# A recommendation tower in four units: two pairs of unit 1 go to other banks, and the last unit's tower work is cut and placed anew

### Which function is being tuned?

```python
e = stack([tbl_f[ids[:, f]] for f in range(32)], axis=1)    # (2048, 32, 64), float32
gram = einsum('bnd,bmd->bnm', e, e)
z = gram[:, rows, cols]                 # rows, cols = triu_indices(32, k=1): 496 products
h = concatenate([z, dense_ctx], axis=1)                     # (2048, 512)
h = maximum(h @ W_top1 + b_top1, 0)                         # 512 -> 512
h = maximum(h @ W_top2 + b_top2, 0)                         # 512 -> 256
y = h @ W_top3                                              # 256 -> 1
```

### Which lines change?

In unit 1, pairs 4 and 5 are selected in front too, in the two banks of the turns (`gat_ps`), between and behind the chunks of unit 0's second round; the waits for the banks are moved accordingly, VectorE's share of the Gram copies stands one pair later, and the gathers tied to chunks get other numbers. In the last unit, one whole layer-1 block of unit 2 stands before each chunk of the first round, and half of a layer-2 output stands behind each chunk of the second. The last half's rows of quarters 2 and 3 are sent from ScalarE's queue, those of quarters 0 and 1 from SyncE's.

```diff
@@ -41,15 +41,15 @@
 MOVES = 3 * Q
 
 NEAR_SPACERS, SPACERS = 1, 3
-NEAR_SPACED = range(48, 62)
+NEAR_SPACED = range(48, 63)
 
 BEHIND = {48: (0, 0, 0), 50: (0, 0, 1), 52: (0, 0, 2), 54: (0, 0, 3),
-          56: (0, 1, 0), 58: (0, 1, 1), 60: (0, 1, 2), 62: (0, 1, 3),
-          90: (1, 0, 0), 92: (1, 0, 1), 94: (1, 0, 2), 96: (1, 0, 3),
-          102: (1, 1, 0), 103: (1, 1, 1), 105: (1, 1, 2), 106: (1, 1, 3),
-          139: (2, 0, 0), 141: (2, 0, 1), 143: (2, 0, 2), 145: (2, 0, 3),
-          151: (2, 1, 0), 152: (2, 1, 1), 154: (2, 1, 2), 155: (2, 1, 3),
-          189: (3, 0, 0), 190: (3, 0, 1), 191: (3, 0, 2)}
+          57: (0, 1, 0), 59: (0, 1, 1), 61: (0, 1, 2), 63: (0, 1, 3),
+          87: (1, 0, 0), 89: (1, 0, 1), 91: (1, 0, 2), 93: (1, 0, 3),
+          99: (1, 1, 0), 100: (1, 1, 1), 102: (1, 1, 2), 103: (1, 1, 3),
+          137: (2, 0, 0), 139: (2, 0, 1), 141: (2, 0, 2), 143: (2, 0, 3),
+          149: (2, 1, 0), 150: (2, 1, 1), 152: (2, 1, 2), 153: (2, 1, 3),
+          187: (3, 0, 0), 189: (3, 0, 1), 191: (3, 0, 2)}
 
 
 def sel_no(u, g):
@@ -152,6 +152,7 @@
         gram_full = sem("gram_full")
         gram_emptied = sem("gram_emptied")
         products_out = sem("products_out")
+        last_rows_out = sem("last_rows_out")
         z_in = [sem(f"z_in{b}") for b in range(2)]
         h1_full = sem("h1_full")
         h1_ready = sem("h1_ready")
@@ -163,7 +164,24 @@
 
         def sel_bank(u, g):
 
-            return tower_ps[:, g - 2, :] if u == 1 and g in (2, 3) else sel_ps[:, sel_no(u, g) % 2, :]
+
+            if u == 1 and g in (2, 3):
+                return tower_ps[:, g - 2, :]
+            if u == 1 and g in (4, 5):
+                return gat_ps[:, g - 4, :]
+            return sel_ps[:, sel_no(u, g) % 2, :]
+
+        def rows_out(queue, done, u, s, of, to):
+
+            g = products[u][0:FIELDS * G_PITCH, :].rearrange("(n t) x -> n t x", t=G_PITCH)
+            half = FIELDS // 2
+            low, high = slice(32 * s, 32 * s + half), slice(32 * s + half, 32 * s + 32)
+            queue.dma_start(g[0:half, 1:FIELDS, to], gram_sb[low, 1:FIELDS, of]).then_inc(done, 16)
+            queue.dma_start(g[half:, half + 1:FIELDS, to], gram_sb[high, half + 1:FIELDS, of]).then_inc(done, 16)
+            queue.dma_start(g[half:, FIELDS:FIELDS + half - 1, to], gram_sb[high, 0:half - 1, of]).then_inc(done, 16)
+
+        def round_rows_out(queue, done, r, s):
+            rows_out(queue, done, LAST, s, slice(64 * r, 64 * r + 64), slice(HALF * r + 64 * s, HALF * r + 64 * s + 64))
 
         block = ctx.enter_context(nc.Block())
 
@@ -183,17 +201,6 @@
                              ids_scratch[u, WIDE * w:WIDE * w + WIDE, :].partition_broadcast(P))\
                   .then_inc(wide_in[w], 16)
 
-            def rows_out(u, s, of, to):
-
-                g = products[u][0:FIELDS * G_PITCH, :].rearrange("(n t) x -> n t x", t=G_PITCH)
-                half = FIELDS // 2
-                low, high = slice(32 * s, 32 * s + half), slice(32 * s + half, 32 * s + 32)
-                sp.dma_start(g[0:half, 1:FIELDS, to], gram_sb[low, 1:FIELDS, of]).then_inc(products_out, 16)
-                sp.dma_start(g[half:, half + 1:FIELDS, to], gram_sb[high, half + 1:FIELDS, of])\
-                  .then_inc(products_out, 16)
-                sp.dma_start(g[half:, FIELDS:FIELDS + half - 1, to], gram_sb[high, 0:half - 1, of])\
-                  .then_inc(products_out, 16)
-
             def rows_back(v):
 
                 u, x0, width = PASSES[v]
@@ -201,7 +208,11 @@
                 if v > 0:
                     sp.wait_ge(h1_full, J1 * min(v, LAST))
                 sp.dma_start(z[P - CTX:P, Q - 1, at], ctx_t[:, UNIT * u + x0:UNIT * u + x0 + width]).then_inc(z_in[v % 2], 16)
-                sp.wait_ge(products_out, 16 * MOVES * (v + 1))
+                if v <= LAST:
+                    sp.wait_ge(products_out, 16 * MOVES * (v + 1))
+                else:
+                    sp.wait_ge(products_out, 16 * (MOVES * v + MOVES // 2))
+                    sp.wait_ge(last_rows_out, 16 * (MOVES // 2))
                 for q in range(Q):
                     diagonals = products[u][q + 1:q + 1 + FIELDS * (G_PITCH + 1), at]\
                         .rearrange("(n t) x -> n t x", t=G_PITCH + 1)[:, 0:4 * Q:4, :]
@@ -243,7 +254,7 @@
                     load_wide(u + 1, w)
                 sp.wait_ge(gram_emptied, 2 * emptied_no(u + 1, 0, 0))
                 for s in range(Q):
-                    rows_out(u, s, slice(0, P), slice(P * s, P * s + P))
+                    rows_out(sp, products_out, u, s, slice(0, P), slice(P * s, P * s + P))
                 rows_back(u)
                 if u > 0:
                     store(u - 1)
@@ -252,8 +263,9 @@
                     sp.wait_ge(gram_emptied, 2 * emptied_no(LAST, 1, 0))
                 else:
                     sp.wait_ge(gram_emptied, 2 * emptied_no(LAST + 1, 0, 0))
-                for s in range(Q):
-                    rows_out(LAST, s, slice(64 * r, 64 * r + 64), slice(HALF * r + 64 * s, HALF * r + 64 * s + 64))
+
+                for s in range(Q if r == 0 else Q // 2):
+                    round_rows_out(sp, products_out, r, s)
                 rows_back(LAST + r)
             store(LAST - 1)
             store(LAST)
@@ -389,15 +401,11 @@
                     act.wait_ge(w_in, 16 * 5)
                 else:
                     layer1(u - 1, 0)
-                    if u < LAST:
-                        layer1(u - 1, 1)
+                    layer1(u - 1, 1)
                 gram(u, 0, 0, (0, 1))
                 if u > 0:
-                    if u < LAST:
-                        layer1(u - 1, 2)
-                        layer1(u - 1, 3)
-                    else:
-                        layer1(u - 1, 1)
+                    layer1(u - 1, 2)
+                    layer1(u - 1, 3)
                 if u == 0:
                     for x in range(N_TURNS):
                         gathered(u, 1, x)
@@ -405,12 +413,15 @@
                 if u > 0:
                     for x in range(N_TURNS):
                         gathered(u, 1, x)
-                if u == LAST:
-                    layer1(u - 1, 2)
                 gram(u, 1, 0, (0, 1) if u < LAST else (0,))
                 if u == LAST:
-                    layer1(u - 1, 3)
+                    layer2(u - 1, (0,))
                     gram(u, 1, 1, (0,))
+                    layer2(u - 1, (1,))
+                    act.wait_ge(gram_emptied, 2 * emptied_no(LAST + 1, 0, 0))
+                    round_rows_out(act, last_rows_out, 1, 2)
+                    layer3(u - 1)
+                    round_rows_out(act, last_rows_out, 1, 3)
                 else:
                     if u > 0:
                         layer2(u - 1, (0,))
@@ -420,8 +431,6 @@
                     if u > 0:
                         layer2(u - 1, (1,))
                     selected(u + 1, 1)
-            layer2(LAST - 1)
-            layer3(LAST - 1)
             for v in (LAST, LAST + 1):
                 for j in range(J1):
                     layer1(v, j)
@@ -482,7 +491,7 @@
             for u in range(1, UNITS):
                 for g in range(N_PAIRS):
                     one_hots(u, g, 0)
-                    if u == 1 and g == 4:
+                    if u == 1 and g == 5:
                         gram(0, 1, 1, (0, 1))
                     one_hots(u, g, 1)
                     if u > 1 and g == 2:
@@ -495,7 +504,9 @@
             def select(u, g, parts=(0, 1)):
                 n = sel_no(u, g)
                 if u == 1 and g in (4, 5) and parts[0] == 0:
-                    pe.wait_ge(sel_emptied, n - 3)
+                    pe.wait_ge(gat_emptied, gat_no(0, 1, N_TURNS - 1) + 1)
+                elif u == 1 and g in (6, 7) and parts[0] == 0:
+                    pe.wait_ge(sel_emptied, n - 5)
                 elif n >= 2 and parts[0] == 0 and not (u == 1 and g in (2, 3)):
                     pe.wait_ge(sel_emptied, n - 1)
                 if u == 0:
@@ -518,7 +529,9 @@
 
             def turn(u, r, x):
                 n = gat_no(u, r, x)
-                if n >= 2:
+                if u == 1 and r == 0 and x < 2:
+                    pe.wait_ge(sel_emptied, sel_no(1, 5 if n % 2 == 1 else 4) + 1)
+                elif n >= 2:
                     pe.wait_ge(gat_emptied, n - 1)
                 pe.wait_ge(rows_in[r][x], 16 * 2 * len(GROUPS[x]) * (u + 1))
                 for at, k in enumerate(GROUPS[x]):
@@ -579,7 +592,7 @@
             select(0, 1)
             pe.wait_ge(ident_ready, 1)
             for u in range(UNITS):
-                for g in range(4 if u == 1 else 2, N_PAIRS):
+                for g in range(6 if u == 1 else 2, N_PAIRS):
                     select(u, g)
                     if g == 2 and u > 1:
                         layer3(u - 2)
@@ -595,9 +608,16 @@
                             turn(0, 1, 2)
                         select(1, c // 2, (c % 2,))
                         gram(0, 0, c)
```

(34 more changed lines are left out.)

### What does the profiler show before the change?

One profiled execution on the slowest core, in us unless ns is written; L12 is line 12 of the kernel. 1 busy time (PEld: TensorE's weight loads), 2 busy tenths in 40 slices (PEclk: granted clock), 3 DMA queues, 4 the chain that ended last, 5 costly groups with the idle time before them and its releaser, 6 DMA issues.

```text
span 426.9 us, 15066 instructions
## 1 busy us (share of the span) xinstructions
PE 384.3 (90%) x6516; PEld 216.1 (51%) x6516; DVE 230.6 (54%) x717; ACT 166.6 (39%) x264; POOL 277.2 (65%) x748
## 2 busy tenths in 40 slices
PE   0677868999959999999999999999999999888998
PEld 0343434555535555555545555566445554555576
DVE  2999999863445987006258987007158982001000
ACT  4347576322128425230354425230354425131222
POOL 6888889854548888556578988555588988300000
PEclk9999999999997999999999999999999999999999
DMA  5953941300107781100077721011077111034510
GB/s 178 381 156 100 302 119 38 73 19 15 20 18 140 161 267 44 20 18 17 17 139 154 227 69 47 16 21 18 18 148 170 28 21 23 14 56 97 96 49 0
DMA packets 38236, 37.51 MB, mean 88 GB/s; under 512 B 13781, under 2 KB 26903, under 8 KB 38042
## 3 DMA queue, kind: packets, MB, share of 16 engines
q1 hardware_dynamic: 31594, 29.04, 27.0%
q0 software_dynamic: 6144, 6.30, 7.2%
q10 hardware_dynamic: 432, 1.21, 0.8%
HBM read 28.45 MB, written 8.09 MB: 86 GB/s over the span
## 4 chain that ended last, share of the span: by engine, by line
PE 76%; DVE 14%; issue 4%; ACT 3%; DMA 2%; DVEq 0%
PE sel_ps L511 40%; PE tower_ps L555 13%; DVE onehot L458 10%; PE gram_ps L540 10%; PE tower_ps L565 6%; PE gat_ps L525 3%; PE tower_ps L511 3%; DVE tabs L446 2%; ACT vecs L321 2%; PE tower_ps L574 2%; DVE work L441 2%; DMA ids_wide<-ids_scratch 1%; DMA ids_scratch<-sel_f 1%; DMA sel_ids<-in_ids_sel_dram 1%; ACT tabs L314 0%
## 5 line engine op out<-in xcount | busy, mean ns | idle before, releaser
L458 DVE TENSOR_SCALAR onehot<-ids_wide,row_ids 128x512 bf16<-128x512 f16 x688 | 202.0, 365 | 99.1 <-PE sel_ps L511 80.5
L511 PE MATMUL sel_ps<-onehot,tabs 128*64 128x512 bf16 x1968 | 224.9, 385 | 31.7 <-DVE onehot L458 16.2
L284 POOL DMA_INDIRECT rows<-in_tbl_dram,gat_ids x192 | 195.2, 1017 | 75.7 <-PE gram_ps L540 54.8
L511 PEld LDWEIGHTS sel_ps<-onehot,tabs 128*64 128x64 bf16 x1968 | 117.7, 111 | 133.6 <-issue 36.5
L321 ACT COPY vecs<-sel_ps 64x256 f32<-64x256 f32 x152 | 92.1, 606 | 102.7 <-PE sel_ps L511 58.4
L280 POOL MEMSET spare<- 128x1 f32 x548 | 81.8, 149 | 20.6
L555 PE MATMUL tower_ps<-work,w_sb 128*128 128x512 f32 (+1 forms) x160 | 59.4, 516 | 0.0
L540 PEld LDWEIGHTS gram_ps<-vecs 64*32 64x32 f32 x4096 | 38.9, 105 | 29.8 <-issue 27.0
L540 PE MATMUL gram_ps<-vecs 64*32 64x32 f32 x4096 | 43.9, 201 | 8.1 <-issue 7.1
L555 PEld LDWEIGHTS tower_ps<-work,w_sb 128*128 128x128 f32 x160 | 28.9, 190 | 18.6 <-issue 16.6
L465 DVE COPY work<-gram_ps 128x512 f32<-128x512 f32 x8 | 5.2, 688 | 56.6 <-PE gram_ps L540 56.6
(11 more groups left out here) (16 smaller groups left out, 41.4 us busy)
## 6 DMA issues: line engine op xcount, KB each, us to landing
ids_wide<-ids_scratch SPq DMA_DIRECT2D x40, 256.0 KB
rows<-in_tbl_dram,gat_ids POOLq DMA_INDIRECT x192
products<-work SPq DMA_DIRECT2D x12, 248.0 KB
products<-work SPq DMA_DIRECT2D x24, 120.0 KB
work<-in_packed_dram SPq DMA_DIRECT2D x5, 512.0 KB
work<-products SPq DMA_DIRECT2D x9, 256.0 KB
work<-in_packed_dram SPq DMA_DIRECT2D x3, 640.0 KB
work<-in_packed_dram ACTq DMA_DIRECT2D x2, 512.0 KB
```

The lines of the kernel that those rows point to most:

```text
L284: nc.gpsimd.indirect_dma_start(out=rows[:, r, k, h, :], out_offset=None, in_=tables[GATHERED[k]], in_offset=bass.IndirectOffsetOnAxis(ap=g ...
L458: last = nc.vector.tensor_scalar(onehot[:, n % RING, c - c0, :], ids_wide[:, k, :], row_ids[chunks[k]][:, c:c + 1], None, ALU.is_equal)
L511: last[at] = nc.tensor.matmul(sel_bank(u, g)[DIM * at:DIM * at + DIM, :], tabs[:, first_chunk[k] + c, part, :], onehot[:, piece_no(u, g, h ...
```

### How fast was the old version?

| | before |
|---|---|
| median of 3 runs | 427.69 us |
| the profiled execution: its own time, its span | 428.72 us, 426.9 us |
| mean granted clock | 0.992 |
| PE busy (matmuls) | 384.3 us (90%) |
| DVE busy, ACT busy, POOL busy | 230.6 us, 166.6 us, 277.2 us |
| chain that ended last: PE, DVE, issue, ACT, DMA | 76%, 14%, 4%, 3%, 2% |
| the last selection of the last unit ends, its last Gram chunk ends | 360.02 us, 392.72 us |
| layers 2 and 3 of unit 2 behind that chunk | 7.06 us and 1.81 us, to 401.59 us |
| first and second short pass | 401.59 to 413.31 us, 413.31 to the end |
| the second half's twelve transfers issued by SyncE | 393.63 to 403.34 us |

### What did the forecast say?

TensorE was taken to bound the kernel before and after (busy 90%); 4.8 us from unit 1 plus net 2.3 us from the last unit make 7.1 us, so 427.7 becomes about 420.7 us, range 417.8 to 424.2 us.

### Did it help?

Faster: a run takes 1.3% less time than it did.

The changed kernel takes 422.48 us (median of 4, 420.53 to 423.39) against 427.57 us beside it: a ratio of 0.9873, 95% interval 0.9838 to 0.9908, or 5.1 us less. Run again with five rounds it took 421.27 us (median of 6) against 427.6 us: 0.9871, interval 0.9837 to 0.9905.

A forecast was written before the change was run, and what follows sets the result against it.

The forecast's parts named there:

- Hiding the wait: Behind unit 0's last Gram chunk: about 8 us of ready pairs hide ScalarE's 2.45 us per pair, removing a 2.54 us wait.
- The clock should stay up: Behind unit 0's last Gram chunk: the granted clock no longer falls to 0.61 and 0.71, estimated to cost 2.3 us.
- The forecast of 4.8 us: Unit 1's front: gain from the hidden wait and the clock staying up; the 1.99 us stall may stay.
- 0.9 us lost to ScalarE's transfers: Last unit: six transfers issued by ScalarE, about 0.7 us each, delay its first relus by about 0.9 us.
- The 1.0 us wait for ScalarE: Last unit: whole layer-1 blocks cover this wait, gaining 1.0 us.
- the 1.8 us of gaps in the first round: Last unit's Gram chunks: whole layer-1 blocks avoid issue gaps seen with half blocks, counted as 1.8 us gained.
- the 0.8 us from gentler gaps: Last unit: gentler gaps gain 0.8 us, one term of about 3.2 us.
- the 0.6 us forecast for the turns: Last unit: a new wait for the turns costs 0.6 us.
- The way to the other side: Stall and slow clock stay, gathers and first half's rows come late, ScalarE's issues stall relus: about 429 us; slower 0.03.

### Why was the prediction right, and where its terms were off?

The forecast was 420.7 us within 417.8 to 424.2 us; measured were 422.48 us and, in a second series, 421.27 us. Direction and range held, and so did the mechanism of the wait; that of the clock held only in part.

**The main cause.** The gain of 5.1 us (ratio 0.9873; 6.3 us in the second series) comes mostly from unit 1, and there from two things. First, TensorE no longer stands idle for 2.54 us behind unit 0's last Gram chunk while ScalarE empties a selection bank. (The profile of the kernel before shows no wait for that time; that it is this one rests on the program, and on the kernel with the wait put back, where TensorE stands for ScalarE's copies in the same place, 2.6 us.) With that one wait put back and all else as changed the kernel took 424.15 us, 1.7 to 2.9 us more; compared at a mean granted clock of 1.00 it is 423.5 us against 420.5 us, so the wait is worth 3.0 us. Second, the clock stays up more often: the mean granted clock was below 1.00 in all of 41 executions of the kernel before and at 1.00 in 5 of 10 of the changed one. With the change in unit 1 alone the kernel took 424.27 us, 3.1 us less than before; with the last unit's change alone 426.88 us, 0.5 us less and not distinguishable from none.

**Hiding the wait was right in mechanism and size.** The forecast was that pairs 4 and 5 in the turns' banks give TensorE about 8 us of ready work, so ScalarE's 2.45 us per pair is hidden. In the chain, the chunk is followed at once by 72 selecting matmuls (7.91 us). Up to the last of unit 1's first three turns TensorE waited for no bank and no gather; for the one-hots of a later pair it waited 0.8 us, where it had waited 0.6 us before.

**"The clock should stay up" was half right, and not for the reason given.** The forecast was that without the wait the clock stays up behind the chunk, which gives back 2.3 us. In the changed kernel's first trace the clock fell all the same behind the remaining stall: 24 selecting matmuls took 4.40 us instead of 2.71 us, 1.7 us lost. In its second trace it did not fall, with the stall at 1.25 us. And with the wait put back the clock was at 1.00 about as often (5 of 9 executions, none of 41 before), and that kernel was still 3.3 us faster than the one before. What keeps the clock up is thus not the missing wait but something in the order of work around it.

**Other gains in front were left out.** The front is what changed around unit 0's second round: the selection of unit 1's pairs 2 to 5 between and behind the chunks. The time from unit 1's pair 2 to its first turn was 47.5 us before (106.33 to 153.80), 42.7 us in the changed kernel's first trace, with the fall, and 40.5 us in the second, without: 4.8 us and 7.0 us less. Other traces agree: with the old front 47.3 us, with the new one 43.5 us with a fall and 41.0 us without. The forecast of 4.8 us had assumed no fall, so it left out some 2 us: a shorter stall (1.25 instead of 1.99 us), and about 1.3 us of gaps and slower chunks and selections before it, which the new order also lost. It is luck that the trace with a fall shows 4.8 us too: a fall and gains that were both not forecast cancelled.

**The last unit was mis-sized.** Forecast were 3.2 us gained in chunks and layers and 0.9 us lost to ScalarE's transfers, net 2.3 us. In the trace without a fall it took to the end of layer 3 of unit 2 41.3 us before and 38.8 us after, so 2.5 us gained; the two short passes took 23.5 us before and 24.4 us after, 0.9 us lost, as forecast; net 1.6 us. The 1.0 us wait for ScalarE and the 1.8 us of gaps in the first round went as forecast. The term that failed is the 0.8 us from gentler gaps in the second round: layer 2 in halves brings them too (0.51, 0.42 and 0.42 us, together 1.35 us, where 1.31 us stood before). And 0.72 us stand idle where a layer-1 half had covered the last turn's copy, near the 0.6 us forecast for the turns. In the first trace the clock fell behind that idle time (four layer-2 matmuls in 3.61 us instead of 1.91 us), so only 1.4 us were gained there; the passes lost 0.4 us, and the net was 1.0 us. The fall is not the idle time's alone, since four other traces have the same 0.72 us and no fall. How much the new tail is worth is uncertain in itself: from unit 2's first layer-1 matmul to the last result the old tail took 64.8 us in the trace of the kernel before, but 63.8 us in that of the kernel with the change in unit 1 alone; the new one took 62.8 to 63.2 us in four traces without a fall and 63.8 us with one.

**The way to the other side did not come.** The first half's rows and the gathers were forecast as a risk; the first short pass started right behind layer 3 in both traces of the changed kernel. Only ScalarE's queue held it: TensorE waited 0.2 us in the first trace and 0.7 us in the second for a relu that stood behind the transfers.

**Why the sum still came out near.** The two traces compared most above are 9.0 us apart (spans of 426.9 and 417.9 us), more than the medians' 5.1 and 6.3 us, since one is a slow execution of its kernel (428.72 us) and the other a fast one (419.69 us). At a mean granted clock of 1.00 the changed kernel took 420.5 us, which is the forecast's 420.7 us; but half of its executions were not there, and the parts differ: 4.8 and 2.3 us were forecast for front and last unit, 7.0 and 1.6 us stand in the trace without a fall. So the near hit is in part luck.

**What stays open.** Why a chunk stalls before its last six matmuls (1.25 to 1.99 us, with no wait shown) is not known. Why the new order keeps the clock up more often is not known either; the other edits in front (gathers behind later chunks, VectorE's share of the copies one pair later) were not tried alone. That idle times close together bring the clock down more often is supported and not proved: with the wait separated from the stall by 4.3 us of work, 5 of 9 executions were at 1.00; with the two next to each other, none of 10 (429.28 us), but that kernel also had a second stall of 1.6 us. The parts' gains (3.1 and 0.5 us) do not add up to 5.1 us, but their intervals (2.0 to 4.7 us, and 1.6 us less to 0.9 us more) leave room for it; at a clock of 1.00 the last unit's part is worth 2.2 us on top of the front part (422.7 and 420.5 us), by the traces in which the tail has no fall 0.6 to 2.0 us. Sending all rows by one queue was not tried, so what two queues alone bring is not known.

### What carries over to other kernels?

In this kernel a bank was waited for because the copy that empties it stood behind a later result in ScalarE's queue; a bank that was idle at that time, another stage's, took away the wait. Before pricing a wait, look at the granted clock behind it, and count what the clock gives back only as a share of executions: here the same kernel took 420.5 us at 1.00 and 422.6 us at 0.996. A low clock behind a wait does not show that the wait brought it down; put the wait back alone to see. When work is moved out of a gap (the layer-1 half behind the turns), look for what it had been covering.

### What did the runs show of the hardware?

TensorE's clock has two levels in these traces. At the full 2.4 GHz a pair of 512-column selecting matmuls takes 0.23 us (24 in 2.71 us), at 1.2 GHz 0.43 us (in the changed kernel's first trace the weight loads of these pairs start every 0.43 us from 123.58 us on). The Trainium skill, "TensorE: Matmul & The Clock Gate", section "What's actually happening", says that the chip samples activity in a way that is not tied to the program, so the same kernel meets it in different phases; the traces fit that without showing the sampling: with one order of work in the front, 24 matmuls behind a stall took 4.40 us in one trace (stall 1.45 us) and 2.71 us in another (stall 1.44 us, the kernel in which half of a layer-1 block was moved behind the last unit's turns). What had not been expected is that TensorE could stand idle twice within 9 us, 1.72 us and 2.4 us, and keep a clock of 1.00 (the kernel with the wait for ScalarE put back), while 1.45 us alone was followed by a fall in the changed kernel's first trace.

Stalls that no wait explains come inside Gram chunks, which are 128 short matmul records in 1.2 us. Behind whole layer-1 blocks of 3.63 us no trace shows one in the first round of the last unit; behind halves of 1.91 us most chunks have one, of 0.2 to 1.0 us; behind the selections in unit 0 they reached 1.99 us, and two chunks in a row brought 1.61 us. Which of the preceding blocks' properties matters was not tested by itself.
